# An attention and expert kernel on one core: the attention turn in another order, a fourth small bank, six halves of x, weights split on ScalarE and VectorE

### Which function is being tuned?

```python
xn = _layernorm(x, axis=-1)
x = x + _L0_attn_ref(xn, ...) + _L0_ffn_ref(xn, router_w, w1, w2)

# attention, per head
def _spherical_features(x, projection):
    x_norm = x / (jnp.linalg.norm(x, axis=-1, keepdims=True) + 1e-08)
    return jax.nn.relu(jnp.einsum('bhsd,hfd->bhsf', x_norm, projection)) + YAT_EPS
Q, K, V = heads(x @ Wq + bq), heads(x @ Wk + bk), heads(x @ Wv + bv)
Qp, Kp = _spherical_features(Q, projection), _spherical_features(K, projection)
KV = jnp.einsum('bhsf,bhsd->bhfd', Kp, V)
QKV = jnp.einsum('bhsf,bhfd->bhsd', Qp, KV)
normalizer = jnp.einsum('bhsf,bhf->bhs', Qp, jnp.sum(Kp, axis=2))[..., None]
out = (QKV / jnp.maximum(normalizer, 1e-06)) @ Wo + bo

# experts: rows ranked per expert in order, at most `capacity` each
h = jax.nn.silu(jnp.einsum('ech,ehf->ecf', buf, w1))
out_buf = jnp.einsum('ecf,efh->ech', h, w2)
```

### What does the change do?

- The first two groups of key features of the next batch are computed at the end of a turn, ahead of its start.
- kvbank also serves as a fourth small bank: seven uses a turn (SIDE) go to it one after another, the others go round the three small banks as before.
- x has six half-batch buffers instead of five. The normalised rows lie in the buffer of the squares, both halves at once, and the residual's factors are kept for two batches. Both x loads are issued at the turn's start.
- Weights: ScalarE wrote a scaled fp32 copy and then the high half, and GpSimd subtracted the two. Now ScalarE writes the scaled high half at once, and VectorE scales and subtracts in one instruction.
- The order of the parts changes on all engines.

The diff, cut; the parts left out are the programs' beginnings, which follow the same order, and buffer declarations:

```diff
--- before.py
+++ after.py
...
 META_ROWS = DUMP + N * TOPK
 GRP = 8
 XR = 4
-HALVES = 5
+HALVES = 6
 XT = 4
 NG = -(-MT // GRP)
...
     return [("attn", n) for n in names]
 
 
-BODY = (attn("rank", "vsum", "kvT") + prep("xT0", "xT1") + attn("cn", "ab0", "ab1", "ab2", "ab3") + prep("xT2", "xT3")
-        + attn("ab4", "ab5", "ab6", "ab7") + prep("v0", "v1", "nrm0", "v2", "nrmT0", "v3") + attn("oT0", "oT1", "out0", "out1")
-        + attn("oT2", "oT3") + prep("v4", "v5") + attn("out2", "out3") + prep("v6", "nrm1", "v7", "nrmT1"))
+BODY = (attn("vsum", "kvT") + prep("xT0", "xT1") + attn("rank", "cn", "ab0", "ab1", "ab2", "ab3")
+        + prep("xT2", "xT3") + attn("ab4", "ab5", "ab6", "ab7") + prep("v0", "v1", "nrm0", "v2", "v3", "nrmT0") + attn("oT0", "oT1")
+        + attn("out0", "out1", "oT2", "oT3") + prep("nrm1", "v4", "v5", "nrmT1") + attn("out2", "out3")
+        + prep("v6", "v7"))
 PREP = [u for u in BODY if u[0] == "prep"]
 TAIL = [u for u in BODY if u[0] == "attn"]
 PER = {"prep": len(PREP), "attn": len(TAIL)}
 NTH = {use: n + 1 for part in (PREP, TAIL) for n, use in enumerate(part)}
 RANK_AT = {"body": 3, "tail": 1}
 SMALL_BANKS = 3
+SIDE = ("kvT", "cn", "nrm0", "nrmT0", "out0", "nrm1", "nrmT1")
 BIG_BANKS = 4
 
 ACT_READS = {"xT0", "xT1", "xT2", "xT3", "oT0", "oT1", "oT2", "oT3", "nrm0", "nrm1", "vsum", "cn"} | {f"v{t}" for t in range(NT)}
...
 SEQ = ([(u[0], u[1], 0) for u in PREP]
        + [(u[0], u[1], b + (u[0] == "prep")) for b in range(B - 1) for u in BODY]
        + [(u[0], u[1], B - 1) for u in TAIL])
-SLOT = {use: n for n, use in enumerate(SEQ)}
+RINGS = {side: [u for u in SEQ if (u[1] in SIDE) == side] for side in (False, True)}
+SLOT = {use: n for ring in RINGS.values() for n, use in enumerate(ring)}
 
 
 def small_use(use, b):
 
 
-    n = SLOT[(use[0], use[1], b)]
-    return n % SMALL_BANKS, SEQ[n - SMALL_BANKS] if n >= SMALL_BANKS else None
+    side = use[1] in SIDE
+    n, depth = SLOT[(use[0], use[1], b)], 1 if side else SMALL_BANKS
+    return SMALL_BANKS if side else n % SMALL_BANKS, RINGS[side][n - depth] if n >= depth else None
 
 
...
             return ctx.enter_context(nc.semaphore(name))
 
         bank = [ctx.enter_context(nc.psum_tensor(f"bank{i}", [P, 512], F32)) for i in range(8)]
-        small = [bank[0], bank[1], bank[6]]
+        small = [bank[0], bank[1], bank[6], bank[7]]
         big = bank[2:6]
         kvbank = bank[7]
...
             return a
 
         x_half = [view([HT, D], F32) for _ in range(HALVES)]
-        xn = view([HT, D], F32)
         xhl = [view([HT, 2, D], F16) for _ in range(2)]
         xT = [view([2 * KC, HS], F16) for _ in range(2)]
         q_hl = [view([KC, 2, HS], F16) for _ in range(2)]
         k_hl = [view([KC, 2, HS], F16) for _ in range(2)]
         sq = view([2, KC, HS], F32)
+        xn = sq.rearrange("p a b c -> p (a b c)").rearrange("p (h t d) -> p h t d", h=2, t=HT)
         v32 = view([NT, D + E], F32)
         vp = view([NT, H, 32], F32)
...
             body = phase == "body"
             if body and x_next:
                 x_load(sp, b + 2, 0)
+                x_load(sp, b + 2, 1)
             if body:
                 xs_store(sp, b + 1, 0)
+                xs_store(sp, b + 1, 1)
             w_store(sp, b, 0)
             w_load(sp, b, 2)
-            if body:
-                xs_store(sp, b + 1, 1)
             w_store(sp, b, 1)
             w_load(sp, b, 3)
-            w_store(sp, b, 2)
-            if body:
-                w_load(sp, b + 1, 0)
             out_store(sp, b, 0)
             out_store(sp, b, 1)
-            if body and x_next:
-                x_load(sp, b + 2, 1)
+            w_store(sp, b, 2)
+            if body:
+                w_load(sp, b + 1, 0)
+            w_store(sp, b, 3)
+            if body:
+                w_load(sp, b + 1, 1)
             out_store(sp, b, 2)
             out_store(sp, b, 3)
-            w_store(sp, b, 3)
-            if body:
-                w_load(sp, b + 1, 1)
 
         def rows_turn(sp, t):
...
             hold(act, w_in[c % 2], (e * 2 + c // 2 + 1) * 16)
             if not (first and c < 2):
                 hold(act, w_out[c % 2], (e * 2 + c // 2) * 16)
-            nc.scalar.activation(w_raw[c % 2], w_raw[c % 2], ACT.Copy, scale=R_SCALE).then_inc(w_scaled, 1)
-            hold(act, w_scaled, e * 4 + c + 1)
-            nc.scalar.activation(w_st[c % 2][:, 0, :], w_raw[c % 2], ACT.Copy).then_inc(w_hi, 1)
+            nc.scalar.activation(w_st[c % 2][:, 0, :], w_raw[c % 2], ACT.Copy, scale=R_SCALE).then_inc(w_hi, 1)
 
         def qk_read_half(act, b, half, n0=0, n1=4):
...
             x_rows = x_in(b, half)
             for t in range(HT):
                 n = half * HT + t
-                ins = nc.scalar.activation(x_rows[:, t, :], x_rows[:, t, :], ACT.Identity, bias=shift[:, n:n + 1],
-                                           scale=grow[:, n:n + 1])
+                ins = nc.scalar.activation(x_rows[:, t, :], x_rows[:, t, :], ACT.Identity, bias=shift[:, b % 2, n:n + 1],
+                                           scale=grow[:, b % 2, n:n + 1])
             ins.then_inc(resid_ready, 1)
 
-        def last_copies(act, phase, b):
-            v_copy(act, phase, b, HT + 2)
...
 
         def act_turn(act, b, phase, first=False):
             body = phase == "body"
-            k_relu(act, b, 0)
-            w_high(act, b, 0, first)
-            k_relu(act, b, 1)
+            k_relu(act, b, 2)
+            k_relu(act, b, 3)
+            if body:
+                xn_high(act, b + 1, 0)
             act.wait_ge(gate_in, b + 1)
             nc.scalar.activation(eg, dl, ACT.Exp, scale=1.0 / R_SCALE).then_inc(gate_exp, 1)
-            k_relu(act, b, 2)
-            w_high(act, b, 1, first)
-            k_relu(act, b, 3)
-            if body:
-                xn_high(act, b + 1, 0)
+            act.wait_ge(vsum_ready, b + 1)
+            q_relu(act, b, 0, 0, 4)
             nc.scalar.copy(cs_b.rearrange("p h d -> p (h d)"), take(act, phase, "attn", "vsum", b)[:, 0:H * (HD + 1)]) \
                 .then_inc(attn_taken, 1)
-            q_relu(act, b, 0)
+            if body:
+                xn_high(act, b + 1, 1)
+            q_relu(act, b, 0, 4, PAIRS)
             if body:
                 xT_copy(act, phase, b + 1, 0)
             nc.scalar.copy(cn_b.rearrange("p h d -> p (h d)"), take(act, phase, "attn", "cn", b)[:, 0:H * (HD + 1)]) \
                 .then_inc(attn_taken, 1)
-            if body:
-                xn_high(act, b + 1, 1)
-            w_high(act, b, 2)
-            if not body:
-                w_high(act, b, 3)
             act.wait_ge(attn_filled, nth("attn", f"ab{HT - 1}", b))
-            q_relu(act, b, 1)
+            q_relu(act, b, 1, 0, PAIRS)
             if body:
                 xT_copy(act, phase, b + 1, 1)
+            w_high(act, b, 0, first)
+            w_high(act, b, 1, first)
+            if body:
                 qk_read_half(act, b + 1, 0, 0, 2)
             o_hi(act, b, 0)
             if body:
...
                 squares_copy(act, phase, b + 1, 0)
                 v_copy(act, phase, b + 1, 2)
                 v_copy(act, phase, b + 1, 3)
+            o_hi(act, b, 1)
             oT_copy(act, phase, b, 0)
-            o_hi(act, b, 1)
             if body:
                 resid_rows(act, b + 1, 0)
                 qk_read_half(act, b + 1, 1, 0, 4)
+                w_high(act, b, 2)
+                squares_copy(act, phase, b + 1, 1)
+            oT_copy(act, phase, b, 1)
+            if not body:
+                w_high(act, b, 2)
                 w_high(act, b, 3)
-                resid_rows(act, b + 1, 1)
-            oT_copy(act, phase, b, 1)
-            if body:
-                v_copy(act, phase, b + 1, HT)
-                v_copy(act, phase, b + 1, HT + 1)
-                last_copies(act, phase, b + 1)
+                return
+            v_copy(act, phase, b + 1, HT)
+            v_copy(act, phase, b + 1, HT + 1)
+            w_high(act, b, 3)
+            k_relu(act, b + 1, 0)
+            resid_rows(act, b + 1, 1)
+            v_copy(act, phase, b + 1, HT + 2)
+            v_copy(act, phase, b + 1, HT + 3)
+            k_relu(act, b + 1, 1)
 
         def silu(act, t, u, first):
             for j in range(4):
...
             v_copy(act, "first", 0, 2)
             v_copy(act, "first", 0, 3)
             qk_read_half(act, 0, 1)
+            squares_copy(act, "first", 0, 1)
             v_copy(act, "first", 0, HT)
             v_copy(act, "first", 0, HT + 1)
-            last_copies(act, "first", 0)
+            k_relu(act, 0, 0)
             for half in range(2):
                 resid_rows(act, 0, half)
+            v_copy(act, "first", 0, HT + 2)
+            v_copy(act, "first", 0, HT + 3)
+            k_relu(act, 0, 1)
             act_turn(act, 0, "body", first=True)
...
 
         def pe_turn(pe, b, phase):
             body = phase == "body"
-            k_features(pe, b, 0)
             for g in range(1, NT // 2):
```

(210 more changed lines are left out.)

14 lines of the change are left out of this document (5 added, 9 removed).

### What did one profiled run look like?

One profiled execution on the slowest core, in us unless ns is written; L12 is line 12 of the kernel. 1 busy time (PEld: TensorE's weight loads), 2 busy tenths in 40 slices (PEclk: granted clock), 3 DMA queues, 4 the chain that ended last, 5 costly groups with the idle time before them and its releaser, 6 DMA issues.

```text
span 1443.7 us, 38151 instructions
## 1 busy us (share of the span) xinstructions
PE 1250.0 (87%) x14334; PEld 994.5 (69%) x14334; DVE 819.6 (57%) x1910; ACT 662.9 (46%) x1140; POOL 763.1 (53%) x692
## 2 busy tenths in 40 slices
PE   4787777878787887754999999999999999999997
PEld 2555445455555554532878888888888888888886
DVE  6795867777786968682534444344444444344442
ACT  3776657677576766741323233332323333332322
POOL 3445445565455454673355555565555555565553
PEclk9888888888888878966999999999999999999999
DMA  4032333132323323325964444444444444344451
GB/s 156 28 107 89 118 88 119 30 129 76 107 75 89 118 75 118 119 72 171 279 167 73 80 75 73 71 75 78 75 75 76 79 75 78 68 78 74 78 78 15
DMA packets 156139, 133.73 MB, mean 93 GB/s; under 512 B 93825, under 2 KB 144258, under 8 KB 154946
## 3 DMA queue, kind: packets, MB, share of 16 engines
q1 hardware_dynamic: 122338, 95.58, 23.2%
q0 software_dynamic: 33632, 35.71, 15.6%
HBM read 61.83 MB, written 52.61 MB: 79 GB/s over the span
## 4 chain that ended last, share of the span: by engine, by line
PE 63%; DVE 16%; ACT 9%; DMA 5%; issue 4%; POOL 3%; SPq 0%; DVEq 0%; ACTq 0%; POOLq 0%
PE bank L948 26%; PE bank L964 25%; DMA area<-in_x_dram 3%; DVE area L1332 2%; DVE area L1218 2%; ACT area L512 2%; PE bank L825 2%; PE bank L732 2%; PE bank L811 2%; DVE area L1198 2%; PE bank L741 1%; ACT area L514 1%; ACT area L582 1%; ACT area L565 1%; ACT area L577 1%
## 5 line engine op out<-in xcount | busy, mean ns | idle before, releaser
L948 PE MATMUL bank<-area 128*128 128x256 f16 x3408 | 387.7, 274 | 18.7 <-DMA area<-xg 15.7
L964 PE MATMUL bank<-area 128*128 x3408 | 383.5, 273 | 0.0
L948 PEld LDWEIGHTS bank<-area 128*128 x3408 | 335.2, 98 | 60.1 <-issue 19.5
L1474 DVE TENSOR_SCALAR area<-area 128x512 f16<-128x512 f32 x284 | 128.5, 452 | 423.1 <-ACT area L639 414.3
L964 PEld LDWEIGHTS bank<-area 128*128 128x128 f16 x3408 | 333.3, 98 | 38.8
L1142 POOL DMA_INDIRECT out_dram<-area,mt x142 | 228.5, 1609 | 240.2 <-ACT area L649 213.7
L639 ACT ACTIVATE area<-bank 128x512 f32<-128x512 f32 x284 | 169.5, 597 | 190.0 <-PE bank L948 189.0
L649 ACT ACTIVATE area<-bank,mt 128x256 f32<-128x256 f32 x142 | 59.5, 470 | 329.5 <-PE bank L964 329.5
L1476 DVE SCALAR_TENSOR_TENSOR area<-area 128x512 f16<-128x512 f32 x284 | 196.7, 693 | 9.8
L1050 POOL DMA_INDIRECT slot_table<-area x128 | 136.7, 1068 | 121.3 <-DVE dump_f L1311 78.7
L1135 POOL DMA_INDIRECT xg<-xn_split,mt x142 | 143.5, 1010 | 44.7 <-issue 43.0
(11 more groups left out here) (178 smaller groups left out, 1499.1 us busy)
## 6 DMA issues: line engine op xcount, KB each, us to landing
area<-in_w_dram SPq DMA_DIRECT2D x32, 512.0 KB, 6.3
experts_split<-area SPq DMA_DIRECT2D x32, 512.0 KB, 4.3
area<-experts_split SPq DMA_DIRECT2D x8, 2048.0 KB, 8.0
area<-in_x_dram SPq DMA_DIRECT2D x16, 512.0 KB, 5.9
xn_split<-area SPq DMA_DIRECT2D x16, 512.0 KB, 3.0
out_dram<-area SPq DMA_DIRECT2D x32, 256.0 KB, 2.7
xg<-xn_split,mt POOLq DMA_INDIRECT x142, 2.9
area<-xg SPq DMA_TRANSPOSE x142
```

The source lines that it names most:

```text
L948: mm = nc.tensor.matmul(big[j][:, i2 * TS:(i2 + 1) * TS], we[:, bass.ds(e * EXPERT + (k * 2048 + wl * 1024 + c * P), P)], moe_xT[t % XT][: ...
L964: mm = nc.tensor.matmul(yb[:, a * D:(a + 1) * D], hT[u % 2][:, c, hl, a * P:(a + 1) * P], we[:, bass.ds(e * EXPERT + off, D)], start=(c == ...
L1474: v.tensor_scalar(hT[u % 2][:, 2 * j:2 * j + 2, 0, :], h32[j], H_SCALE, None, ALU.mult).then_inc(mh_step, 1)
```

### How long did it take before?

| | us |
|---|---|
| median of 3 runs | 1439.71 (1437.99 to 1441.45) |
| profiled execution, own time | 1445.27 |
| its span | 1443.7 |
| TensorE busy | 1250.0 (87%) |
| VectorE busy | 819.6 (57%) |
| GpSimd busy | 763.1 (53%) |
| ScalarE busy | 662.9 (46%) |

### Faster or slower?

New time over old: 0.9633, so faster.

| | before | after |
|---|---|---|
| median, us | 1440.58 (1437.99 to 1445.14, 4 runs) | 1388.57 (1384.25 to 1391.52, 4 runs) |
| span of the profiled execution, us | 1443.7 | 1386.2 |
| TensorE busy, us | 1250.0 | 1202.6 |
| VectorE busy, us | 819.6 | 839.0 |
| ScalarE busy, us | 662.9 | 627.9 |

The ratio is 0.9633, 95% interval 0.9597 to 0.9669: 52 us faster.

The account below looks back on a forecast made before the run. It took an attention turn, 77.2 us and filled by no engine, to be bound by a chain mostly through VectorE. Terms -39 -27 +34 -13 = -45 us took 1439.7 to 1395 us, range 1362 to 1430.

Parts of the forecast that it names:

- the x load: Attention turns: a sixth half buffer lets both loads go at the turn's start; about 6.5 us in six turns, -39 us.
- the weight split: Attention turns: weight subtraction leaves GpSimd for VectorE; -27 us from shorter normalisation, +34 us of added VectorE instructions.
- a load that merely uncovers the next wait: Attention turns: with 2 us more of key-value bank waits at each of three places, about 1455 us; slower given 0.11.
- Normalisation beside GpSimd: VectorE's normalisation: long instructions, mean 811 ns against some 325, run beside GpSimd's weight subtraction; its leaving gives about -27 us.
- Weight subtraction on VectorE: Attention turns: four added VectorE instructions, about 1.2 us each, 4.9 us a turn; +34 us in full if VectorE stays bound.
- The order: TensorE in attention turns: next turn's key features fill its wait for norms, query-feature waits shrink perhaps two fifths; -13 us.
- The fourth small bank: Key-value bank: seven uses a turn each wait for their reader in strict order; the strongest way to end slower, about 1455 us.
- The last turn about the same: Last attention turn: claimed to stay about the same, with no term in the sum.
- a higher clock: TensorE: if fewer gaps also raise its granted clock, the time ends lower than 1395 us; no size given.

### Why was the prediction right, and which steps of its sum were not?

The kernel went from 1440.6 to 1388.6 us, ratio 0.9633 (0.9597 to 0.9669). The forecast was 1395 us, 45 us faster, from 1362 to 1430: the time lies in the range, and the reason given first, a turn bound by a chain through VectorE with a needless wait for an x load in it, is what the runs show. That the sum came so close is in part luck: it gave 11 us too much to the x load and 20 us too little to the weight split, and these errors have opposite signs.

The main cause is the x load, about half of the gain. Put in one after the other, the sixth half buffer is worth 28 us, the new weight split 13, and the rest of the change, mainly the new order, 12; the last two are each uncertain by 8 to 9 us.

**Main cause: the x load that waited for its buffer.** Before, the second half of x could be loaded only when the second of the turn's four output tiles had been drained (not the last, as the forecast says), and VectorE's row statistics stood waiting 40.1 us in six turns; TensorE's value products waited 19.0 us behind the output drain that follows. With a sixth half buffer, and nothing else of the change but the room for it, the kernel before fell by 28 us (ratio 0.9806, 0.9775 to 0.9836); with the sixth buffer taken from the changed kernel it lost 25 us again, and the wait was back, 32.2 us in six turns. So this is half of the gain. The forecast priced it at 39 us, the whole wait: the step that failed is to count a removed wait in full. VectorE came earlier to the next thing that it needed, the output products of TensorE, and its wait for those went from 8.5 to 24.9 us. The forecast had named this, a load that merely uncovers the next wait, only as a way to end slower.

**Normalisation beside GpSimd, forecast 27 us.** The forecast laid the whole lengthening of VectorE's normalisation to GpSimd's weight subtraction. Its instructions did fall from 0.81 to 0.41 us on average. The forecast set them against 0.325 us, a quarter of a row of four instructions that overlap; alone one takes 0.40, so that all of the lengthening would have been 23 us. And with GpSimd's weight subtraction left out of the old order they fell only to 0.58 us and the kernel gained 11 us (give or take 8); the other part was GpSimd's sums of the values, and the new order moved the normalisation away from them. It also put another VectorE instruction in the way of a GpSimd one: a cast of 128x272, which met the end of the weight subtraction and took 0.56 us, now meets GpSimd's subtraction of the x halves and takes 1.96, with 8.2 us of TensorE waits behind it over the whole run. The term was mis-sized by laying all of the lengthening to one of two neighbours, and by overlooking the cast.

**Weight subtraction on VectorE, forecast +34 us.** The instructions were sized rightly, 1.24 us each against 1.2 forecast. Their effect was not: in the old order with six buffers, moving the subtraction from GpSimd to VectorE was 13 us faster, and dropping it altogether 11 us, two results that can't be told apart. So the split as a whole, 7 us slower by the forecast (34 less 27), made the kernel faster. VectorE still had idle time in each turn there, and ScalarE, which the forecast left off the path, lost a pass whose absence shows: TensorE's waits for its copies of the transposed outputs fell from 14.4 to 6.7 us, and stayed at 14.4 where the subtraction was dropped but the pass kept. How much VectorE's instructions would cost without that pass going was not run. The step that failed is "Those 34 us count in full if VectorE stays the bound": an engine through which most of the chain passes but that idles 16 us in a turn (it was busy 314.9 of 400 us there, in turns of 74.8) is not a bound for work put into its gaps.

**The order, forecast 13 us.** The forecast let the next turn's key features fill TensorE's wait for norms, and two fifths of TensorE's waits for the low halves of the query features go. The whole change is 12 us (give or take 9) below the old order with six buffers and the new weight split. With the key features put back behind, the changed kernel lost about 8 us and 2.3 us a turn, and VectorE waited for the key-value sums in all turns, 22.3 us instead of 9.6. TensorE's waits for the low halves of the query features shrank from 37.5 to 16.0 us over the run, but 13.1 us of waits for the same instructions came up at the attention products. The term was right in size as far as this can be told; part of its reason was a wait that moved.

**The fourth small bank, the forecast's way to end slower.** It feared that seven uses a turn that share the key-value bank would wait for one another. They cost nothing and win nothing that can be measured: without the bank the ratio is 0.9620 (0.9597 to 0.9644) against 0.9633.

**"The last turn about the same."** True in sum, and it hides two things that cancel. VectorE's copy of the key-value bank, one a turn, marks the turns. The interval from the seventh to the eighth and last copy shrank by 11.9 us (81.7 to 69.8), and the stretch from the last copy to the end grew by 12.7 us (818.6 to 831.3). Part of both is that the expert slots and the tile table, VectorE's work ahead of that copy before, now stand behind it; they stand in the middle of the last turn's chain. Moving the table, some 6 us, out of there took the time to a ratio of 0.9560 (0.9536 to 0.9585).

The parts do not add up as if each were alone: 25 us for the buffer, 37 us for the weight split and 8 us for the key features, each taken back from the changed kernel, are 70 us of a gain of 52. The split is the one that depends on the rest. In the new order GpSimd's refinement of the norms and its sums are needed soon, so that a subtraction put between them delays the chain: 4.9 us a turn. Another 18 us came at the end of the attention stage, where the scatter of the expert slots stood behind two subtractions, and these had waited 31.3 us for ScalarE. How much of that another place on GpSimd would save was not tried.

TensorE's granted clock rose too: from 120 to 520 us it was 0.83 before and 0.88 after. With the sixth buffer alone it was already 0.87; in the changed kernel with five buffers it was 0.83 again, and with the key features put back behind, 0.84. TensorE's idle time in those 400 us was nearly the same before and after (86 and 83 us), so the total of its gaps does not explain the clock; which of them do is open. For the same work TensorE's busy time fell from 62.0 us a turn (313.7 in 400 us, turns of 79.1) to 55.1, more than the clock alone would give by these averages (62.0 times 0.83 / 0.88 is 58.5). The forecast had named a higher clock as the reason to end below its sum, and the time did end 6 us below it; how many of the 52 us the clock carries was not isolated.

### What carries over to other kernels?

Where a chain of waits runs through a load that waits for a buffer, a further buffer is the first thing to try, but count as its gain at most what is left before the next wait of the same engine: here 28 us came of a wait of 40. Price work that is put on an engine by the gaps it falls into, not by its length: 33 us of new VectorE instructions in 480 us, with a ScalarE pass gone in exchange, cost nothing that can be measured while VectorE idled in each turn. Before laying a lengthened instruction to one neighbour, look at what else ran beside it. And when a turn is reordered, read the last turn by itself, since it has no next turn to hide what was moved.

### What did the runs show of the hardware?

A VectorE instruction that meets a GpSimd one can be held up until that one has ended. In the changed kernel GpSimd's subtraction of the x halves runs from 281.66 to 283.78 us, and VectorE's cast beside it ends 0.16 us later, after 1.96 us instead of 0.30 (the shortest in the trace, with no GpSimd instruction beside it). It is so in each of the seven turns in which they meet, 1.95 to 1.96 us. The VectorE instruction before it, from PSUM, ran at its usual length:

```profile
281.65 0.30 DVE L1330 TENSOR_TENSOR area<-bank,area 64x136 f32<-64x136 f32 x1
281.66 2.12 POOL L1023 TENSOR_TENSOR area<-area 128x1024 f16<-128x1024 f32 x1 [1.15 <-ACT area L544]
281.98 1.96 DVE L1333 CAST area<-area 128x272 f16<-128x272 f32 x1
```

The Trainium skill, in "SBUF — State Buffer", section "SBUF: two separate sides", says of the port pair that VectorE and GpSimd share: "The shared pair is an **exclusive lock**, not a bandwidth split", held for the whole instruction by the one that starts first; VectorE takes part in it with an instruction that uses both of its ports, and the page counts casts among those that can, or with one that has two inputs in SBUF. The cast that ends 0.16 us after GpSimd's instruction agrees with it. The same page, section "Who interferes with whom", says that a VectorE instruction with both inputs in SBUF also contends with GpSimd's reads. With the subtraction back on GpSimd in the changed kernel, VectorE's product of the values, two inputs in SBUF, took 3.41 us against 1.22 where it began just after one of GpSimd's sums (281.81 and 281.80 us), which agrees as well.

VectorE's low halves of the query features read one input from PSUM, and took 682 ns on average before and 683 after; in the kernel before, the 37 that ran beside GpSimd's weight subtraction took 678 to 692 ns, and all 128 of them 669 to 692.
